# Routed low-rank experts in one fused kernel: the chosen experts' factors fetched per sample, and the first product reshaped

**Trace summary.** How to read it: one execution, slowest core, us unless ns; L and a number is a source line. 1 busy time by engine, 2 the same in 40 slices (tenths; PEclk the granted TensorE clock), 3 DMA queues, 4 the chain that set the end, 5 groups by cost and what they waited for, 6 DMA issues and landing times.

```text
span 598.9 us, 14579 instructions
## 1 busy us (share of the span) xinstructions
PE 560.8 (94%) x6022; PEld 439.4 (73%) x6022; DVE 418.8 (70%) x1045; ACT 259.2 (43%) x511; POOL 242.7 (41%) x278
## 2 busy tenths in 40 slices
PE   6778989999999999999999999999999999999797
PEld 3566767877887877677677787787787877787576
DVE  7778898888797777558566667576475666574664
ACT  2354436355454553332644444535436335424342
POOL 5375437233170533255352542543433425516000
PEclk9799999999999999999999999999999999999999
DMA  8340622000000000000000001001010010010012
GB/s 310 99 156 2 199 90 73 1 10 11 1 11 2 1 2 1 2 1 1 3 2 1 2 2 32 1 3 32 2 33 1 1 34 1 1 32 2 2 33 63
DMA packets 10605, 18.81 MB, mean 31 GB/s; under 512 B 1902, under 2 KB 7966, under 8 KB 10541
## 3 DMA queue, kind: packets, MB, share of 16 engines
q1 hardware_dynamic: 9819, 17.80, 8.8%
q0 software_dynamic: 672, 0.05, 0.3%
q10 hardware_dynamic: 50, 0.04, 0.0%
HBM read 12.94 MB, written 3.74 MB: 28 GB/s over the span
## 4 chain that ended last, share of the span: by engine, by line
PE 79%; DVE 11%; ACT 3%; POOL 3%; DMA 2%; issue 2%; DVEq 0%; POOLq 0%; ACTq 0%
PE psA L540 35%; PE psS L596 14%; PE psO L675 9%; PE psO L540 8%; PE psN L686 4%; DVE probs L965 3%; PE psN L696 2%; DVE mtop L973 2%; PE psS L614 2%; PE psA L550 2%; POOL gath L1293 2%; DMA gath<-in_coeff,idx 1%; PE psA L630 1%; ACT q_full L820 1%; DMA hid<-z 1%
## 5 line engine op out<-in xcount | busy, mean ns | idle before, releaser
L1252 POOL TENSOR_SCALAR q_half<-q_full,parity 128x456 f32<-128x456 f32 x62 | 89.2, 1450 | 102.5 <-ACT q_full L820 90.2
L965 DVE TENSOR_TENSOR probs<-psS,mask 114x912 f32<-114x912 f32 x64 | 67.8, 1100 | 15.7 <-PE psS L596 15.6
L973 DVE TENSOR_REDUCE mtop<-psS 114x8 f32<-114x912 f32 x64 | 67.9, 1102 | 10.9 <-PE psS L596 10.7
L840 ACT ACTIVATE probs<-psS 114x912 f32<-114x912 f32 x64 | 56.1, 929 | 21.1 <-PE psS L596 21.1
L596 PE MATMUL psS<-q_half,k_full 32*114 32x228 f32 x1024 | 63.5, 362 | 0.8 <-POOL q_half L1252 0.8
L675 PE MATMUL psO<-probs,v_ext 114*32 114x114 f32 x2048 | 63.2, 264 | 0.0
L1252 POOL TENSOR_SCALAR k_half<-k_full,parity 128x456 f32<-128x456 f32 x32 | 45.3, 1427 | 41.2 <-ACT k_full L820 41.2
L854 ACT ACTIVATE avT<-psO 128x456 f32<-128x456 f32 x64 | 35.3, 551 | 55.1 <-PE psO L675 55.1
L675 PEld LDWEIGHTS psO<-probs,v_ext 114*32 114x32 f32 x2048 | 47.5, 109 | 13.3 <-issue 8.0
L596 PEld LDWEIGHTS psS<-q_half,k_full 32*114 32x114 f32 x1024 | 45.5, 172 | 7.5 <-issue 6.4
L1244 POOL TENSOR_TENSOR rstd<-ve,nhalf 114x4 f32<-114x4 f32 x16 | 16.7, 1045 | 81.4 <-DVE mneg L952 71.3
(11 more groups left out here) (258 smaller groups left out, 1397.0 us busy)
## 6 DMA issues: line engine op xcount, KB each, us to landing
xin<-in_xin SPq DMA_DIRECT2D x9, 896.0 KB, 6.0
out<-hid SPq DMA_DIRECT2D x7, 308.0 KB
hid<-z SPq DMA_DIRECT2D x9, 128.0 KB, 2.6
out<-hid SPq DMA_DIRECT2D x7, 144.0 KB
wraw<-in_w_proj SPq DMA_DIRECT2D x2, 384.0 KB, 3.6
rows<-in_rows SPq DMA_DIRECT2D x1, 512.0 KB, 5.9
gath<-in_coeff,idx POOLq DMA_INDIRECT x20, 3.5
out<-hid SPq DMA_DIRECT2D x4, 77.0 KB
```

Source lines behind the costliest of these rows:

```text
L840: nc.scalar.activation(of_pair(probs[s % 2], p), pair(p), ACT.Exp).then_inc(probs_ready.of(g).sem, 1)
L965: nc.vector.tensor_tensor(of_pair(probs[s % 2], p), pair(p), mask[:].unsqueeze(1).unsqueeze(1).broadcast_to([T, 2, SLOTS, T]), ALU.mult).t ...
L973: nc.vector.tensor_reduce(mtop[s][:, 2 * p:2 * p + 2], pair(p), AX.X, ALU.max).then_inc(max_done.sem, 1)
L1252: ins = nc.gpsimd.tensor_scalar(half[tensor][g % 2][:, cc, par], full[tensor][g % 2][:, cc], parity[:, par:par + 1], None, ALU.mult)
```

**Timings so far.**

| what | value |
|---|---|
| median of three runs | 600.54 us |
| the profiled execution's own time | 601.32 us |
| its span | 598.9 us |
| TensorE (PE) busy | 560.8 us, 94% |
| VectorE (DVE) busy | 418.8 us, 70% |
| ScalarE (ACT) busy | 259.2 us, 43% |
| GpSimd (POOL) busy | 242.7 us, 41% |
| chain that ended last, PE's share | 79% |
| PE busy in the steady mixture step, 432 to 473 us | 40.19 of 41.00 us |

**Computes.**

```python
E, TOPK, R = (8, 2, 16)
D, H, GH = (256, 16, 64)

def _svd_moe(x, Wm, U, S, V, b, idx, gates):
    main = jnp.einsum('bsd,od->bso', x, Wm)
    Ug, Sg, Vg = (U[idx], S[idx], V[idx])
    xv = jnp.einsum('bsd,bkrd->bksr', x, Vg)
    xvs = xv * Sg[:, :, None, :]
    eo = jnp.einsum('bksr,bkor->bkso', xvs, Ug)
    expert = jnp.einsum('bkso,bk->bso', eo, gates)
    return main + expert + b
...
pooled = hidden_states.mean(axis=1)
h = jax.nn.relu(pooled @ gw1.T + gb1)
logits = h @ gw2.T + gb2
top_vals, top_idx = jax.lax.top_k(logits, TOPK)
gates = jax.nn.softmax(top_vals, axis=-1)
q = _svd_moe(hidden_states, qWm, qU, qS, qV, qb, top_idx, gates) * SCALE
k = _svd_moe(hidden_states, kWm, kU, kS, kV, kb, top_idx, gates)
v = _svd_moe(hidden_states, vWm, vU, vS, vV, vb, top_idx, gates)
```

**Patch.** For q, k and v only the two chosen experts of each sample are used. The sync engine (SP) reads each of the eight indices of a group from `topi` into a register, and issues two DMAs with it, one for V (48 KB) and one for U and S (16 rows of 3 KB): 16 DMAs for a group. `XV` becomes 24 fp32 products of 114 columns each, with 32 weight columns per sample, four samples side by side in the 128 columns of the array. Its input `x_plain` is the sum of the two split parts, made by GpSimd (`XP`). The scale is evicted through `w_sel`, which is zero where a sample's rows meet another sample's columns. The resident V and U of q, k and v, with their loads and splits, are gone.

```diff
-        ("QM", 1, 0), ("QM", 1, 1), ("KM", 1, 0), ("KM", 1, 1), ("G", 2, 1), ("LN", 3), ("HB", 1),
+        ("QM", 1, 0), ("QM", 1, 1), ("XP", 2), ("KM", 1, 0), ("KM", 1, 1), ("G", 2, 1), ("LN", 3), ("HB", 1),
...
 QK:
-                        products.append((u_w[name][:, cols], xvs[tensor][:]))
+                        products.append((u_sel[g % 2][:, tensor * D + cc * 128:tensor * D + (cc + 1) * 128], xvs[tensor][:]))
...
 G_ on PE:
+                        nc.tensor.transpose(ps[:, G:2 * G], gown[:].rearrange("p s k r -> p (s k r)"), ident[0:G, 0:G]
...
 XV on PE:
                     if n == 0:
-                        low_ready.wait(pe, g, KC - 1)
-                    products = []
+                        x_ready.wait(pe, g, 0)
+                        v_selected.wait(pe, g, 2 * G - 1)
                     for kc in range(KC):
-                        at = (slice(None), kc)
-                        products += split_products("vT_" + PROJ[n], at, g % 2, at, True)
-                    accumulate(ps[:, 0:GT], *products).then_inc(xv_filled.sem, 1)
+                        for s in range(G):
+                            rows = v_sel[:, 2 * s:2 * s + 2].rearrange("p i (r c) -> p (i r) c", r=R)
+                            mm = nc.tensor.matmul(ps[2 * R * s:2 * R * (s + 1), 0:T],
+                                                  rows[:, :, n * KC + kc], x_plain[:, kc, s * T:(s + 1) * T],
+                                                  start=kc == 0, stop=kc == KC - 1, skip_group_check=True)
+                    mm.then_inc(xv_filled.sem, 1)
...
 G_ on DVE:
+                        u_selected.wait(dve, g, 2 * G - 1)
+                        xvs_ready.wait(dve, g - 1, 2)
+                        for i in range(3):
+                            nc.vector.tensor_scalar(w_sel[:, i], ps[:, G:2 * G], u_sel[g % 2][:, 3 * D + i:3 * D + i + 1],
+                                                    None, ALU.mult).then_inc(cT_ready.sem, 1)
...
 GpSimd:
+                def XP(g):
+                    low_ready.wait(pool, g, KC - 1)
+                    xv_filled.wait(pool, g - 1, 2)
+                    nc.gpsimd.tensor_tensor(x_plain[:], xnT[g % 2][:].bitcast(F32), xnT_low[g % 2][:].bitcast(F32), ALU.add
+                                            ).then_inc(x_ready.sem, 1)
...
 SP:
+                def select(g):
+                    top_ready.wait(sp, g, 1)
+                    xv_filled.wait(sp, g - 1, 2)
+                    v_filled.wait(sp, g - 2, 1)
+                    for s in range(G):
+                        for i in range(2):
+                            chosen = sp.value_load(topi[s:s + 1, i:i + 1], min_val=0, max_val=E - 1)
+                            at = slice((2 * s + i) * R, (2 * s + i + 1) * R)
+                            sp.dma_start(v_sel[:, 2 * s + i], A["v_sel"][chosen]).then_inc(v_selected.sem, 16)
+                            sp.dma_start(u_sel[g % 2][at], A["u_sel"][chosen]).then_inc(u_selected.sem, 16)
```

More of the change, by code:

```diff
@@ L50 @@
 NCOLS = 22
-MIXES, RESTS = 8, 7
+MIXES, RESTS = 5, 4
+SEL = G * 2 * R
+VSEL, USEL = 3 * KC * R, 3 * D + 3
 ROWS = ("bproj", "g2", "b2", "ob")
@@ L98 @@
 LINEAR_ONLY = ("ET", "EX", "TS", "TE", "GA", "OUT")
-MIXTURE_ONLY = ("HB", "G", "XV", "M", "MT", "MX", "KM", "OV", "OM")
+MIXTURE_ONLY = ("HB", "XP", "G", "XV", "M", "MT", "MX", "KM", "OV", "OM")
 FIRST_ORDER = dict(
@@ L306, in layer_event @@
             return LayerEvent(sem(f"{name}_lin"), sem(f"{name}_mix"), per_group)
-        hid, ident, upper, lower, plain, u_w = (k[n] for n in ("hid", "ident", "upper", "lower", "plain", "uT"))
+        hid, ident, upper, lower, plain, v_sel = (k[n] for n in ("hid", "ident", "upper", "lower", "plain", "v_sel"))
         wraw, wg, xvo_high, xvo_low, gwide, cT = (
@@ L324, in network @@
         two = sb("two", [128, PCH, 2])
[L325 to L328, removed]
+        with ExitStack() as first:
+            wsum, ybias, yt, *z = (first.enter_context(nc.sbuf_tensor(name, [128, D], F32))
+                                   for name in ("wsum", "ybias", "yt", "z0", "z1"))
+        x_plain = sb("x_plain", [128, KC, GT])
+        w_sel = sb("w_sel", [128, 3, G])
+        gown = sb("gown", [G, G, 2, R])
+        sb("z_rest", [128, 5 * D - KC * GT - 3 * G - SEL])
+        u_sel = [sb(f"u_sel{p}", [SEL, USEL]) for p in range(2)]
         pstat = sb("pstat", [128, BLOCKS, 2, 6])
@@ L443, in network @@
         h1_ready, lg_filled = mixture_event("h1_ready"), mixture_event("lg_filled")
-        top_ready, gate = mixture_event("top_ready", 2), mixture_event("gate", 9)
+        top_ready, gate = mixture_event("top_ready", 2), mixture_event("gate", 10)
         gexp_ready = mixture_event("gexp_ready")
@@ L454, in network @@
         mpart = mixture_event("mpart", 2 * G)
+        v_selected, u_selected = mixture_event("v_selected", 2 * G, 16), mixture_event("u_selected", 2 * G, 16)
+        x_ready = mixture_event("x_ready")
         w_loaded, cols_loaded, rows_loaded = sem("w_loaded"), sem("cols_loaded"), sem("rows_loaded")
@@ L562, in QK @@
                             pe.wait_ge(lin_lower, 3)
+                        if g == NG:
+                            pe.wait_ge(w_lower, 3)
                     cols = slice(cc * 128, (cc + 1) * 128)
@@ L585, in V @@
                         if mix:
-                            products.append((xvs[2][:, cols], u_w["v"][:]))
+                            products.append((xvs[2][:, cols], u_sel[g % 2][:, 2 * D:3 * D]))
                         mm = accumulate(ps[0:T, i * D:(i + 1) * D], *products)
@@ L645, in G_ @@
                         ps = next_a(("G", g, n, 0), cT_ready, g, 3)
-                        gate.wait(pe, g, 8)
-                        nc.tensor.transpose(ps[:, 0:G], gwide[:].rearrange("p e r -> p (e r)"), ident[0:G, 0:G]
+                        gate.wait(pe, g, 9)
+                        nc.tensor.transpose(ps[:, 0:G], gwide[:].rearrange("p e r -> p (e r)"), ident[0:G, 0:G])
+                        nc.tensor.transpose(ps[:, G:2 * G], gown[:].rearrange("p s k r -> p (s k r)"), ident[0:G, 0:G]
                                             ).then_inc(gt_filled.sem, 1)
@@ L907, in store_last_image, with rest_landed @@
                         act.dma_start(out[b, first:last], hid[TXT + first:TXT + last, b]).then_inc(stored, 16)
-                def split_vT():
-                    split("vT_", "qkv")
+                def rest_landed():
                     act.wait_ge(rest_loaded, 16 * RESTS)
@@ L929, in _ @@
                 run("act", dict(XT=XT, QK=QK, V=V, SX=SX, G=G_, AV=AV, TC=TC, LNX=LNX, TE=TE, ET=ET, EX=EX,
-                                SPLIT=SPLIT), {2: split_mT, 3: split_vT, 6: split_o})
+                                SPLIT=SPLIT), {2: split_mT, 3: rest_landed, 6: split_o})
                 store_last_image()
@@ L1004, in G_ @@
                         top_ready.wait(dve, g, 0)
+                        u_selected.wait(dve, g - 1, 2 * G - 1)
                         nc.vector.max_index(topi[:], top[:], ps[0:G, 0:E]).then_inc(top_ready.sem, 1)
@@ L1007, in G_ @@
                         gt_filled.wait(dve, g, 0)
-                        for i in range(4):
-                            nc.vector.tensor_scalar(cT[:, i, span(g)], ps[:, 0:G], col("svals", i), None,
-                                                    ALU.mult).then_inc(cT_ready.sem, 1)
+                        nc.vector.tensor_scalar(cT[:, 3, span(g)], ps[:, 0:G], col("svals", 3), None,
+                                                ALU.mult).then_inc(cT_ready.sem, 1)
+                        u_selected.wait(dve, g, 2 * G - 1)
[3 more added lines that the diff above has]
+                                                    None, ALU.mult).then_inc(cT_ready.sem, 1)
                 def XV(g, n):
@@ L1017, in XV @@
                         xvs[n][:].rearrange("p (b t) -> p b t", b=G),
-                        ring("XV", g, n, 0)[:, 0:GT].rearrange("p (b t) -> p b t", b=G),
-                        cT[:, n, span(g)].unsqueeze(2).broadcast_to([128, G, T]), ALU.mult
+                        ring("XV", g, n, 0)[:, 0:T].unsqueeze(1).broadcast_to([128, G, T]),
+                        w_sel[:, n].unsqueeze(2).broadcast_to([128, G, T]), ALU.mult
                     ).then_inc(xvs_ready.sem, 1)
@@ L1280, in G_ @@
                     chained(8, nc.gpsimd.tensor_copy(gwide[:], gates[:].unsqueeze(2).broadcast_to([G, E, R])))
+                    chained(9, nc.gpsimd.tensor_tensor(
+                        gown[:], gval[:].unsqueeze(1).unsqueeze(3).broadcast_to([G, G, 2, R]),
+                        ident[0:G, 0:G].unsqueeze(2).unsqueeze(3).broadcast_to([G, G, 2, R]), ALU.mult))
+                def XP(g):
[3 more added lines that the diff above has]
+                                            ).then_inc(x_ready.sem, 1)
                 def HB(g):
@@ L1334, in later_constants @@
                     pool.wait_ge(init_pool, 4)
-                def rests_vT():
```

(37 more changed lines are left out.)

**Estimate beforehand.** TensorE was taken to bound the mixture (busy 40.2 of 41.0 us); XV's 5.7 us wait less the 2.3 us gain, net 3.4 us a group, made +27 us over 8 groups: 628 us, range 604 to 665 us.

**After the run.** New time over old: 1.0889, so slower.

The changed kernel takes 654.35 us (653.75 to 654.63, four runs) against 600.48 us for the kernel before on the same chip: the ratio is 1.0889, 95% interval 1.0875 to 1.0902, or +53.9 us. The forecast of 628 us in a range of 604 to 665 us had the direction; the time lies well above its likeliest case. The profiled execution has a span of 652.9 us.

The account below looks back on a forecast made before the run.

Parts of the forecast that it names:

- The wait: XV's wait for the last V: chain of about 15 us against a 9.2 us window, 5.7 us lost a group.
- The price of a register read: SP's read of an index out of SBUF with address arithmetic: estimated 0.65 us, 5.2 us for 8; 1.3 us gives about +69 us.
- The gain of the narrow products: XV on TensorE: 24 narrow fp32 products take 1.5 us instead of 3.8 us, saving 2.3 us a group, 18 us in all.
- The rival: SP's register reads hide behind the issues, XV waits only 0.5 us, time near 586 us; chance of faster 0.11.

**Why the prediction was right in direction and short by half.**

The main cause is the fetch of the chosen experts' V and U. With nothing fetched or read per group, and all else of the changed kernel kept, the time is 600.0 us in place of 654.35 us: 54.3 us, the whole loss. TensorE's list is strictly in order, and the first low-rank product waits for a chain that the sync engine can start only when the router's indices are there: eight times a register load, its arithmetic and two DMA issues, then a landing.

- **The wait (right).** The prediction put the chain at 15.0 us from the indices to the last V, against a window of 9.2 us between the indices and the place of the first low-rank product in TensorE's list, and so 5.7 us of waiting a group. Measured: 14.3 us in a steady step, a window of 9.2 us, 5.0 us of waiting there, and 6.0 us a group over all eight, since the first groups have a shorter window. The landing counted was one issue late: the last V is the fifteenth of the sixteen issues.
- **The price of a register read (right, as an estimate).** It had no row and was taken as 0.65 us, with 1.3 us as the worse case (which would have ended at 669 us, above the range). Measured: 1.62 us for one index with its two issues, 2 x 0.47 us for two issues with fixed addresses, so 0.68 us. The load alone is 0.28 us in the median, register arithmetic 0.15 us more. The Trainium skill, "DMA: Bandwidth & Descriptors", section "Latency and other measured facts", states about 600 ns as the floor of a register load; this trace has 0.28 us for the load alone, and the measurement decides.
- **The gain of the narrow products (the step that failed).** The prediction subtracted 2.3 us a group, 18 us in all, because TensorE was busy for 40.2 of 41.0 us. The saving on TensorE is real (0.62 + 1.02 = 1.6 us for the 24 narrow products in place of 3.8 us), but the stretch in which they stand is bounded by another chain: ScalarE's exp of the scores, the k_half by q_full product that waits for it, VectorE's two maxima and the evictions behind them. From the transposition of the gates to the next step's product of probabilities and v_ext a steady step takes 7.37 us in the kernel before and 7.38 us in the changed one without its fetches. The kernel before with 15 of the 18 products left out, 3.1 us a group, took 602.9 us against 600.9 us, and its steady stretch was 7.37 us again: no gain. Its first groups did gain about 2 us, and lost more than that to stretches at half clock. So the term came to 0 us, not 18 us.
- **The clock (left out).** After the wait TensorE ran at a granted clock of 0.50, the 1.2 GHz level, for about 6 us, with products of 256 columns at a step of 0.22 us in place of 0.12 us. That the idling is the reason is shown: with the wait filled by 28 products that nobody reads, the clock stayed at 1.00 in the steady step and the time was 649.1 us, 5.3 us less, though three of the eight groups still had 3.4 us at half clock and the products overshot the wait a little. The Trainium skill, "TensorE: Matmul & The Clock Gate", section "HAM oscillation — how this bites in real kernels", describes waits for a DMA that throttle TensorE anew each time around a loop; the trace agrees, with a dip in each of the eight groups.
- **The rival (fell).** It had the register reads hide behind the issues, with 586 us. The trace has them strictly one after the other. And even with no fetch at all the time was 600.0 us, so the other side was never to be reached in this order of the work.

The sum as measured: 48.3 us of waiting for V in the eight groups, nothing for the narrower products, and the 5.3 us that filling the wait gave back make 53.6 us, of +53.9 us measured. It is an account and not a proof of each share, as the 5.3 us is a net figure. The forecast had 8 x 5.7 = 46 us of waiting less 18 us. Its range held the time because the wait was priced well; the middle was short by the gain that was not there (18 us), the clock that was not thought of (5 us) and 2 us of waiting in the first groups.

What each link of the hidden chain, exp and maxima, contributes was not tried; shown is only that the first low-rank products are not on it.

**What to carry to other kernels.**

A busy share of 98% does not say that an engine bounds every stretch: before subtracting a saving, follow the stretch from one fixed event to the next and see whether another engine's chain fills it to the same length. A fetch whose address the kernel computes is a serial chain of loads, issues and a landing; add up its links and hold them against the time between the index and its first use, for the first rounds of the pipeline too, where that window is shorter. A wait on an engine with an in-order list costs its own length and, on TensorE, some half-clock work behind it: here 6.0 us a group, and 5.3 us in all for the clock.

**What the runs showed of the hardware.**

- An index read from SBUF into a register of the sync engine took 0.28 us in the median of 64 (0.27 to 0.47), and 0.74 us passed from the start of the load (419.13 us) to the start of its V issue (419.87 us). Nothing of it overlapped the issues: 1.62 us for each index with two DMAs, 1.10 us with one, eight in a row.
- A DMA of fixed address was issued every 0.47 us.
- A V transfer of 48 KB in rows of 384 B landed 1.8 us after its issue, the U and S rows after 1.9 us, in the median of 64 each (1.6 to 3.0 us).
- Sixteen fp32 products of 114 columns and 32 weight columns, four side by side, with strided weights (one element in six), took 1.02 us, about the 0.99 us of the 16 with the contiguous weights of v_ext.
- The clock fell to half in each of the eight groups in which TensorE had idled for 4.6 to 9.3 us. It also fell behind two idles of 0.6 and 1.7 us with 4.6 us of work in between. Behind a single idle of 1.6 us it stayed at 1.00 in two groups of one kernel (at 432.7 and 479.1 us) and fell in two others (at 525.4 and 573.3 us).
